# A spiking-attention and FFN layer on one core: unread matmuls between two value products and ahead of later transposed bins, and three bins moved behind scores 5, 7 and 9

## The chip, the cores and the metric

The kernel runs on one core of a Trainium2 chip. The metric is the device time of one execution in microseconds. Engines are named as in the profile: PE is TensorE (PEld its weight loads), DVE VectorE, ACT ScalarE, POOL GpSimd, SP SyncE, the engine that issues the loads here.

## The reference

One pre-norm layer over x of shape (2, 1024, 128): attention with 16 heads of width 8 in hyperbolic space, then a gated FFN of width 384. Cut to what is computed per head:

```python
tq, sq = _expmap0_split(q); tk, sk = _expmap0_split(k)
neg_inner = einsum('bhie,bhje->bhij', tq, tk) - einsum('bhid,bhjd->bhij', sq, sk)
dist = arccosh(maximum(neg_inner, 1.0 + 1e-07))
scores = where(causal, -dist ** 2 / sqrt(D), -inf)
attn = softmax(scores) * spike_mask
y = einsum('bhij,bhjd->bhid', attn, v)
...
x = x + (y @ W_out + b_out)
x = x + (silu(xn @ wg.T) * (xn @ wu.T)) @ wd.T
```

## The kernel before

There are 32 units (a batch and a head), in 8 groups of 4. A group is worked through in two half-steps, `(g, 0)` and `(g, 1)`; half-step `(g, h)` takes the square roots and logarithms of units `2h` and `2h+1` of group `g`, and in the same time finishes the two units before them. All engines run hand-written programs of such half-steps (`pe_step`, `act_step`, `dve_step`), most of them in a hardware loop, and meet at semaphores. One unit goes through these stages:

- scores (`scores`, L845, L848): 12 pieces of up to 512 columns, one matmul each, with a mask added by a second one on the eight pieces that touch the diagonal. They use three PSUM banks in turn, so score `i` waits until clamp `i-3` on DVE has read its bank.
- clamps (`clamp`, L620): DVE moves each piece to the buffer `Z` with a lower limit.
- two square roots over the whole unit on ACT (`roots`, L410, L411), their sum on DVE (`add_roots`, L629), the logarithm on ACT (`log`, L406), its square on DVE (`square`, L633). GpSimd builds a diagonal of row minima from the result (L311).
- nine bins (`transposed`): each is four 128x128 transposes (L862) and one or two matmuls that add the diagonal (L870), into one of three PSUM banks in turn. Bin `k` waits until the exponential of bin `k-3` has read its bank; for bins 0 to 2 that is the exponential 6 to 8 of the unit before.
- nine exponentials on ACT (`exps`, L420), one per bin.
- the value product (`values`, L886): 12 matmuls into the one bank `O0`, so the next unit's product waits until DVE has copied this one's (`save`, L640). Then four small matmuls (`summed`, L897) gather the rows in bank `S0`, of which columns 0 to 287 are used. Once in a group, in half-step `(g, 1)`, DVE divides the gathered rows (`normalise`, L653 to L662) before it goes on to its next clamps.

PE's program of one half-step is a fixed list: the 12 scores of unit `2h+1`; the two value products of the units that were finished before, with their sums; nine bins of the first unit under way; the second sum; then the 12 scores of the next half-step's first unit, in which bins 0, 1 and 2 of the second unit under way are put behind the scores named in `BIN_AFTER` (2, 4 and 6); then bins 3 to 8 of that unit. ACT's is: four roots, a table load, exponentials 0 to 5 of the first unit, a logarithm, exponentials 6 to 8, the second logarithm, exponentials 0 to 8 of the second unit, a table load. DVE's is: clamps of unit `2h+1`, square, copy, sum of roots, copy, sum of roots, (in `(g, 1)`) the division, clamps of the next first unit, square.

Of the kernel before, what the change touches and what calls it, by code (L numbers as in the profile page):

```python
# [36 lines left out]
P = 128  # L37
# [16 lines left out]
Z0, T0, O0, S0 = 0, NZB, NZB + NTB, NZB + NTB + 1  # L54
# [9 lines left out]
def width(c, jt):  # L64
    return (4 * c + 4 - max(jt, 4 * c)) * P
# [11 lines left out]
def unit(g, u):  # L77

    return g * U + u


def prev(g, h):

    return [(g, 0), (g, 1)] if h else [(g - 1, 2), (g - 1, 3)]


def prev2(g, h):

    return [(g - 1, 2 * h), (g - 1, 2 * h + 1)]


def after(g, h):

    return [(g + 1, 0), (g + 1, 1)] if h else [(g, 2), (g, 3)]


EXPS = 6
BIN_AFTER = (2, 4, 6)
EPS_LN = 1e-5
ONE_EPS = float(np.float32(1.0 + 1e-7))  # L100
MASKED = 1e35
# [11 lines left out]
def layer(nc, x, w_qkv, b_qkv, w_out, b_out, w_sur, b_sur, threshold, w_gate, w_up, w_down, out):  # L113
    with ExitStack() as ctx:
        def sb(name, shape, dt=fp32):
            return ctx.enter_context(nc.sbuf_tensor(name, shape, dt))

        def sem(name):
            return ctx.enter_context(nc.semaphore(name))
# [23 lines left out]
        ident = sb("ident", [P, P])  # L143
        identb = sb("identb", [P, P], bf16)
        nidentb = sb("nidentb", [P, P], bf16)
        nident = sb("nident", [P, P])
# [13 lines left out]
        PS = ctx.enter_context(nc.psum_tensor("PS", [P, 8, BANK], fp32))  # L160
# [51 lines left out]
        t_ready, p_ready, pv_done, o_saved, den_step, y_norm = (sem(n) for n in (  # L212
            "t_ready", "p_ready", "pv_done", "o_saved", "den_step", "y_norm"))
# [575 lines left out]
        def _(pe):  # L789
            mm = nc.tensor.matmul  # L790


            def transposes(bank, srcs):
                for i, src in enumerate(srcs):
                    last = mm(PS[:, bank, i * P:(i + 1) * P], src, ident[:], is_transpose=True, start=(i == 0), stop=True,
                              skip_group_check=True)
                return last
# [15 lines left out]
            def split_rests(b):  # L813

                for k in range(4):
                    n, s = k // 2, k % 2
                    pe.wait_ge(hat_ready, 2 * b + n + 1)
                    if b:
                        pe.wait_ge(h3_ready, k + 1)
                    transposes(QKV_BANKS[k], [uq[:, NT * b + 4 * n + i, s * C:(s + 1) * C] for i in range(4)]  # L820
                               ).then_inc(hatT_ready, 1)
                for k, part in SPLIT_ORDER:
                    n, s = k // 2, k % 2
                    pe.wait_ge((h1_ready, h2_ready)[part], 4 * b + k + 1)
                    mm(PS[:, QKV_BANKS[k], :], nidentb[:], split[b][:, s, part, n * BANK:(n + 1) * BANK],
                       start=False, stop=True, skip_group_check=True).then_inc((r1_ready, r2_ready)[part], 1)
# [10 lines left out]
            def scores(g, u, i, first=False):  # L837

                (t, c), e, pr, bank = PIECES[i], ROWS * (u % 2), u // 2, Z0 + i % NZB
                w = min((t + 1) * P - c * BANK, BANK)  # L840
                if i == 0:
                    pe.wait_ge(stacks[u], g * NSTK + NSTK)
                if not (first and u * NP + i < NZB):
                    pe.wait_ge(z_used, g * (U * NP) + (u * NP + i + 1 - NZB))
                last = mm(PS[:, bank, 0:w], Qs[e:e + ROWS, pr, t * P:(t + 1) * P],  # L845
                          Ks[e:e + ROWS, pr, c * BANK:c * BANK + w], start=True, stop=True)
                if c == t // 4:
                    last = mm(PS[:, bank, w - P:w], identb[:], maskb[:], start=False, stop=True,  # L848
                              skip_group_check=True)
                last.then_inc(z_ready, 1)  # L850

            def transposed(g, u, k, first=False):

                bank = T0 + k % NTB
                if k == 0:
                    pe.wait_ge(sq_ready, unit(g, u) + 1)
                if not (first and k < NTB):
                    pe.wait_ge(p_ready, unit(g, u) * NB + (k + 1 - NTB))
                o = 0
                for c, jt in BINS[k]:  # L860
                    for t in range(max(jt, 4 * c), 4 * c + 4):
                        mm(PS[:, bank, o:o + P], Z[:, u, OFF[t] + jt * P:OFF[t] + (jt + 1) * P], ident[:],  # L862
                           is_transpose=True, start=(o == 0), stop=True, skip_group_check=True)
                        o += P
                if k == 0:
                    pe.wait_ge(diag_ready, unit(g, u) + 1)
                o = 0
                for c, jt in BINS[k]:
                    w = width(c, jt)
                    last = mm(PS[:, bank, o:o + w], onesb[:], Dg[:, u % 2, max(jt, 4 * c):4 * c + 4, :],  # L870
                              start=False, stop=True, skip_group_check=True)
                    o += w
                last.then_inc(t_ready, 1)

            def values(g, u):

                if u == 0:
                    pe.wait_ge(v_ready, g + 1)
                pe.wait_ge(p_ready, (unit(g, u) + 1) * NB)
                if not (isinstance(g, int) and unit(g, u) == 0):  # L880
                    pe.wait_ge(o_saved, unit(g, u))
                for i, (c, jt) in enumerate(VALUES):
                    k, o = PLACE[c, jt]
                    w, q = width(c, jt), 32 * (jt % 4)
                    v = Vg[:, jt, u, (1 - c) * VW:2 * VW]
                    last = mm(PS[q:q + (1 + c) * VW, O0, BANK - w:BANK], v, PT[:, u % 2, k, o:o + w],  # L886
                              start=(i < 4), stop=True, skip_group_check=True)
                last.then_inc(pv_done, 1)

            def summed(g, u):  # L890

                if u == 0:
                    pe.wait_ge(y_norm, g + 1)
                pe.wait_ge(o_saved, unit(g, u) + 1)
                yt = PS[:, S0, u * NT * VW:(u + 1) * NT * VW].rearrange("p (c i w) -> p c i w", c=2, w=VW)
                for i in range(4):
                    last = mm(yt[:, :, i, :], yS[:, u % 2, i * P:(i + 1) * P], sel[:], start=True, stop=True)  # L897
                last.then_inc(y_summed, 1)


            def y_transposes(b):
                pe.wait_ge(y_norm, QUADS * (b + 1) + 1)
                pe.wait_ge(z_used, G * U * NP)
                for n in range(2):
                    transposes(YT0[b] + n, [Y[:, NT * b + 4 * n + i, :] for i in range(4)]).then_inc(e_yT, 1)
# [37 lines left out]
            def pe_step(g, h, begin=False, first=False, last=False, end=False):  # L943

                if begin:
                    for i in range(NP):
                        scores(g, 0, i, first=True)
                if not end:
                    for i in range(NP):
                        scores(g, 2 * h + 1, i, first=begin)  # L950
                if begin:
                    split_rests(1)
                if not first:
                    values(*prev2(g, h)[0])
                    values(*prev2(g, h)[1])
                    summed(*prev2(g, h)[0])
                if not begin:
                    for k in range(NTB):
                        transposed(*prev(g, h)[0], k, first=first)
                if end:  # L960
                    x_transposes(0)
                elif last:
                    y_transposes(0)
                if not begin:
                    for k in range(NTB, NB):
                        transposed(*prev(g, h)[0], k)
                if not first:
                    summed(*prev2(g, h)[1])
                if last and not end:
                    out_projection(0)  # L970
                for i in range(NP):
                    if not last:
                        scores(*after(g, h)[0], i)
                    if not begin and i in BIN_AFTER:
                        transposed(*prev(g, h)[1], BIN_AFTER.index(i))
                if end:
                    values(*prev(g, h)[0])
                if not begin:
                    for k in range(len(BIN_AFTER), NB):
                        transposed(*prev(g, h)[1], k)  # L980
# [57 lines left out]
```

## Time and profile before

| | us |
|---|---|
| time, median of 3 runs | 788.6 (784.01 to 789.07) |
| span of the profiled execution | 786.3 |
| what lies around the span, median less span | 2.3 |
| DVE busy | 641.4 (82%) |
| ACT busy | 626.7 (80%) |
| PE busy | 624.4 (79%) |
| mean granted clock of TensorE, of 1.00 | 0.822 |

No time of the profiled execution other than its span is at hand, so the median of the runs stands for it; the span lies within the three runs' spread of it. The half-steps fill the span from about 105 to 690 us. A half-step is read here from the start of one first square root on ACT to the next. A granted clock of 1.00 is TensorE's upper level (2.4 GHz), 0.50 its lower (1.2 GHz).

### The profile page before, as it was taken

The numbers are of one execution on the slowest core, as the hardware profiler recorded it, in microseconds if no ns is written. First come the engines' busy times: TensorE is split into PE (matmuls) and PEld (weight loads), VectorE is DVE, ScalarE is ACT, GpSimd is POOL, SyncE is SP. The second block draws the span as 40 slices with busy tenths as digits, with TensorE's granted clock in tenths as the row PEclk, the third lists the DMA queues.
The fourth block names the chain that finished last, engine by engine and source line by source line (L and its number), as shares of the span: only waits on it lengthen the run. The fifth ranks groups of instructions, "written<-read, shape, count | busy, mean of one in ns | idle before, by whom it ended". The sixth has DMA issues, their size and how long they took to land.

```text
span 786.3 us, 10640 instructions
## 1 busy us (share of the span) xinstructions
PE 624.4 (79%) x3513; PEld 360.5 (46%) x3513; DVE 641.4 (82%) x1161; ACT 626.7 (80%) x482; POOL 120.5 (15%) x75
## 2 busy tenths in 40 slices
PE   2636565978897979888889797979788979868997
PEld 1322223544553536354545363636354535455674
DVE  5887998798979697989896969798989796975152
ACT  2223988799979799999997979999999797983631
POOL 2025005000100030103000301020103010304000
PEclk9856556789869799798986979979898697987999
DMA  4004330000000000000000000000000000000000
GB/s 111 0 0 51 84 107 28 14 14 14 14 15 14 14 15 13 14 13 13 13 13 13 13 10 17 9 18 12 15 13 13 0 1 0 1 1 1 1 25 30
DMA packets 13561, 15.08 MB, mean 19 GB/s; under 512 B 2400, under 2 KB 7904, under 8 KB 13536
## 3 DMA queue, kind: packets, MB, share of 16 engines
q1 hardware_dynamic: 12528, 14.23, 7.0%
q10 hardware_dynamic: 1008, 0.53, 0.3%
q8 instruction: 15, 0.25, 0.1%
q14 instruction: 10, 0.08, 0.0%
HBM read 9.50 MB, written 4.19 MB: 17 GB/s over the span
## 4 chain that ended last, share of the span: by engine, by line
PE 41%; ACT 26%; issue 16%; DVE 15%; DMA 1%; SPq 1%; ACTq 0%; DVEq 0%
PE PS L862 14%; ACT X L410 11%; PE PS L845 7%; ACT Z L411 7%; PE PS L870 6%; DVE Z L620 4%; PE PS L886 4%; DVE Z L633 3%; ACT PT L420 3%; PE PS L848 2%; ACT Z L406 2%; ACT L410 2%; ACT L449 1%; PE PS L928 1%; PE PS L939 1%
## 5 line engine op out<-in xcount | busy, mean ns | idle before, releaser
L620 DVE TENSOR_SCALAR_CACHE_REDUCE Z<-PS 128x512 f32<-128x512 f32 (+3 forms) x384 | 195.1, 554 | 67.1 <-PE PS L848 61.8
L862 PE MATMUL PS<-ident,Z 128*128 128x128 f32 x1152 | 202.7, 305 | 43.1 <-ACT PT L420 43.1
L420 ACT ACTIVATE PT<-PS 128x512 f32<-128x512 f32 x288 | 163.6, 602 | 67.8 <-PE PS L870 61.7
L862 PEld LDWEIGHTS PS<-ident,Z 128*128 128x128 f32 x1152 | 157.0, 159 | 81.3 <-ACT PT L420 42.8
L629 DVE TENSOR_TENSOR Z<-Z,X 128x4616 f32<-128x4616 f32 x32 | 178.6, 5588 | 0.0
L845 PE MATMUL PS<-Ks,Qs 64*128 64x512 bf16 (+3 forms) x384 | 147.8, 415 | 25.9 <-DVE Z L620 21.4
L633 DVE TENSOR_TENSOR Z<-Z 128x4616 f32<-128x4616 f32 x32 | 158.6, 4960 | 0.0
L311 POOL TENSOR_TENSOR Dg<-nident,Z 128x1024 bf16<-128x1024 f32 x32 | 70.0, 2188 | 534.4 <-DVE Z L633 534.4
L886 PE MATMUL PS<-PT,Vg 128*18 128x512 f32 (+7 forms) x768 | 110.3, 615 | 42.1 <-DVE yS L640 42.1
L410 ACT ACTIVATE X<-Z,mhalf 128x4616 f32<-128x4616 f32 x32 | 132.3, 4136 | 12.8 <-DVE Z L624 12.6
L411 ACT ACTIVATE Z<-Z,phalf 128x4616 f32<-128x4616 f32 x32 | 132.1, 4128 | 0.0
L406 ACT ACTIVATE Z<-Z 128x4616 f32<-128x4616 f32 x32 | 129.7, 4057 | 0.0
L870 PE MATMUL PS<-Dg,onesb 128*128 128x512 bf16 (+3 forms) x384 | 122.6, 362 | 0.0
L886 PEld LDWEIGHTS PS<-PT,Vg 128*18 128x18 f32 (+1 forms) x768 | 36.3, 113 | 103.1 <-issue 91.5
L845 PEld LDWEIGHTS PS<-Ks,Qs 64*128 64x128 bf16 x384 | 35.7, 96 | 86.5 <-DVE Z L620 50.1
L848 PE MATMUL PS<-maskb,identb 128*128 128x128 bf16 x256 | 65.0, 254 | 0.0
L848 PEld LDWEIGHTS PS<-maskb,identb 128*128 128x128 bf16 x256 | 25.4, 99 | 61.2 <-issue 51.8
L870 PEld LDWEIGHTS PS<-Dg,onesb 128*128 128x128 bf16 x384 | 41.3, 108 | 1.9
L897 PEld LDWEIGHTS PS<-sel,yS 128*128 128x128 f32 x256 | 31.2, 191 | 14.9 <-issue 14.0
L640 DVE COPY yS<-PS 128x512 f32<-128x512 f32 x32 | 21.8, 681 | 18.4 <-PE PS L886 13.9
L897 PE MATMUL PS<-sel,yS 128*128 128x18 f32 x256 | 33.2, 263 | 0.0
L620 DVE DVE_READ_ACCUMULATOR Z<-PS 128x1 f32 x384 | 31.8, 83 | 0.1
(131 smaller groups left out, 358.3 us busy)
## 6 DMA issues: line engine op xcount, KB each, us to landing
Qs<-qk_parts SPq DMA_DIRECT2D x56, 48.0 KB
Ks<-qk_parts SPq DMA_DIRECT2D x56, 48.0 KB
qk_parts<-Z SPq DMA_DIRECT2D x6, 256.0 KB, 3.9
qk_parts<-PT SPq DMA_DIRECT2D x6, 256.0 KB, 3.2
xres<-in_L_attn_x SPq DMA_DIRECT2D x4, 256.0 KB, 5.6
out<-X SPq DMA_DIRECT2D x4, 256.0 KB, 2.3
Qs<-qk_parts SPq DMA_DIRECT2D x28, 32.0 KB
Ks<-qk_parts SPq DMA_DIRECT2D x28, 32.0 KB
```

The lines of the kernel that those rows point to most:

```text
L406: nc.scalar.activation(Z[:, u, 0:FB], Z[:, u, 0:FB], ACT.Ln).then_inc(log_ready, 1)
L410: nc.scalar.activation(X[:, u % 2, :], Z[:, u, 0:FB], ACT.Sqrt, scale=0.5, bias=mhalf[:])
L411: nc.scalar.activation(Z[:, u, 0:FB], Z[:, u, 0:FB], ACT.Sqrt, scale=0.5, bias=phalf[:]).then_inc(roots_ready, 1)
L420: nc.scalar.activation(PT[:, u % 2, k, :], PS[:, T0 + k % NTB, :], ACT.Exp, scale=-SIGMA).then_inc(p_ready, 1)
L620: nc.vector.tensor_scalar(Z[:, u, own:own + w], PS[:, Z0 + i % NZB, 0:w], ONE_EPS, None, ALU.max, ALU.min, accum_out=Z[:, u, col:col + 1]) ...
L629: nc.vector.tensor_tensor(Z[:, u, 0:FB], Z[:, u, 0:FB], X[:, u % 2, :], ALU.add).then_inc(sum_ready, 1)
L633: nc.vector.tensor_tensor(Z[:, u, 0:FB], Z[:, u, 0:FB], Z[:, u, 0:FB], ALU.mult).then_inc(sq_ready, 1)
L845: last = mm(PS[:, bank, 0:w], Qs[e:e + ROWS, pr, t * P:(t + 1) * P], Ks[e:e + ROWS, pr, c * BANK:c * BANK + w], start=True, stop=True)
L848: last = mm(PS[:, bank, w - P:w], identb[:], maskb[:], start=False, stop=True, skip_group_check=True)
L862: mm(PS[:, bank, o:o + P], Z[:, u, OFF[t] + jt * P:OFF[t] + (jt + 1) * P], ident[:], is_transpose=True, start=(o == 0), stop=True, skip_gr ...
L870: last = mm(PS[:, bank, o:o + w], onesb[:], Dg[:, u % 2, max(jt, 4 * c):4 * c + 4, :], start=False, stop=True, skip_group_check=True)
L886: last = mm(PS[q:q + (1 + c) * VW, O0, BANK - w:BANK], v, PT[:, u % 2, k, o:o + w], start=(i < 4), stop=True, skip_group_check=True)
```

## The change

A function `keep_warm(bank, n)` issues `n` fp32 matmuls of 128x128 by 128x128, the identity by the negative identity, into columns 384 to 511 of a PSUM bank. Nothing reads the result from `S0`; from `O0` the copy takes it along into rows that the gathering matmul multiplies by zero. Eight stand between the two value products of each half-step (in `S0`; in `(g, 0)` behind a wait for an earlier division, which the sum behind them waits for too); four stand ahead of bin 3 of the second unit (in `O0`). The first half-steps have neither the four nor, where they have no value product, the eight. Bins 0, 1 and 2 of the second unit move from behind scores 2, 4 and 6 to behind scores 5, 7 and 9, in every half-step that has both.

```diff
-BIN_AFTER = (2, 4, 6)
+BIN_AFTER = (5, 7, 9)
+IDLE_AT = 3 * P
...
+            def keep_warm(bank, n):
+                for i in range(n):
+                    mm(PS[:, bank, IDLE_AT:IDLE_AT + P], ident[:], nident[:], start=True, stop=True)
...
                 if not first:
                     values(*prev2(g, h)[0])
+                    if h == 0 and not (isinstance(g, int) and g < 1):
+                        pe.wait_ge(y_norm, g)
+                    keep_warm(S0, 8)
                     values(*prev2(g, h)[1])
                     summed(*prev2(g, h)[0])
...
                 if end:
                     values(*prev(g, h)[0])
+                if not begin and not first and not end:
+                    keep_warm(O0, 4)
                 if not begin:
                     for k in range(len(BIN_AFTER), NB):
                         transposed(*prev(g, h)[1], k)
```

On PE, between the two value products of a half-step, there stands before (18 and 9 are rows of the result, the second number its columns):

```order
L886 MATMUL PS<-PT,Vg 9x384
L886 MATMUL PS<-PT,Vg 9x256
L886 MATMUL PS<-PT,Vg 9x128
L886 MATMUL PS<-PT,Vg 18x512 x5
L886 MATMUL PS<-PT,Vg 18x384
```

and after, with every line number one higher:

```order
L887 MATMUL PS<-PT,Vg 9x384
L887 MATMUL PS<-PT,Vg 9x256
L887 MATMUL PS<-PT,Vg 9x128
L905 MATMUL PS<-nident,ident 128x128 x8
L887 MATMUL PS<-PT,Vg 18x512 x5
L887 MATMUL PS<-PT,Vg 18x384
```

The eight new matmuls (L905) stand ahead of the second product, whose first matmul waits for DVE's copy.

On PE, from score 2 of the next first unit on, there stands before (L845 a score, L848 its mask, L862 and L870 a bin):

```order
L845 MATMUL PS<-Ks,Qs 128x384
L848 MATMUL PS<-maskb,identb 128x128
L862 MATMUL PS<-ident,Z 128x128 x4
L870 MATMUL PS<-Dg,onesb 128x512
L845 MATMUL PS<-Ks,Qs 128x512
L848 MATMUL PS<-maskb,identb 128x128
L845 MATMUL PS<-Ks,Qs 128x512
L862 MATMUL PS<-ident,Z 128x128 x4
L870 MATMUL PS<-Dg,onesb 128x384
L870 MATMUL PS<-Dg,onesb 128x128
```

and after, from the same score 2:

```order
L846 MATMUL PS<-Ks,Qs 128x384
L849 MATMUL PS<-maskb,identb 128x128
L846 MATMUL PS<-Ks,Qs 128x512
L849 MATMUL PS<-maskb,identb 128x128
L846 MATMUL PS<-Ks,Qs 128x512
L846 MATMUL PS<-Ks,Qs 128x128
L849 MATMUL PS<-maskb,identb 128x128
L863 MATMUL PS<-ident,Z 128x128 x4
L871 MATMUL PS<-Dg,onesb 128x512
L846 MATMUL PS<-Ks,Qs 128x512
```

Scores 3, 4 and 5 now stand ahead of bin 0, where before they stood behind it and behind the wait for the exponential that it has.

On PE, at the end of the same scores, there stands before:

```order
L845 MATMUL PS<-Ks,Qs 128x256
L848 MATMUL PS<-maskb,identb 128x128
L845 MATMUL PS<-Ks,Qs 128x512
L845 MATMUL PS<-Ks,Qs 128x384
L848 MATMUL PS<-maskb,identb 128x128
L845 MATMUL PS<-Ks,Qs 128x512 x2
L848 MATMUL PS<-maskb,identb 128x128
L862 MATMUL PS<-ident,Z 128x128 x4
L870 MATMUL PS<-Dg,onesb 128x512
```

and after:

```order
L846 MATMUL PS<-Ks,Qs 128x512
L846 MATMUL PS<-Ks,Qs 128x384
L849 MATMUL PS<-maskb,identb 128x128
L863 MATMUL PS<-ident,Z 128x128 x4
L871 MATMUL PS<-Dg,onesb 128x256 x2
L846 MATMUL PS<-Ks,Qs 128x512 x2
L849 MATMUL PS<-maskb,identb 128x128
L905 MATMUL PS<-nident,ident 128x128 x4
L863 MATMUL PS<-ident,Z 128x128 x4
L871 MATMUL PS<-Dg,onesb 128x512
```

Before, five scores (7 to 11) stand between bin 2 and bin 3; after, two scores and the four new matmuls.

## Rows read from the trace of the kernel before

**Rows 1.** Page part 1: busy us, share of the span, instructions.
```profile
PE 624.4 (79%) x3513; PEld 360.5 (46%) x3513; DVE 641.4 (82%) x1161; ACT 626.7 (80%) x482; POOL 120.5 (15%) x75
```

**Rows 2.** Groups by line: shapes, count | busy us, mean ns | idle before, releaser.
```profile
L420 ACT ACTIVATE PT<-PS 128x512 f32<-128x512 f32 x288 | 163.6, 602 | 67.8 <-PE PS L870 61.7
```

**Rows 3.** Half-steps: us, busy PE, PEld, DVE, ACT, POOL (instructions); clock, DMA, GB/s.
```profile
191.39:235.14 43.75, 39.47 (x204) 21.66 (x204) 37.12 (x67) 36.87 (x26) 7.15 (x4) 0.73 0.05 13
235.14:276.54 41.40, 34.69 (x202) 19.81 (x201) 34.75 (x57) 36.67 (x26) 3.38 (x3) 0.84 0.05 14
...
390.43:433.08 42.65, 37.75 (x205) 21.02 (x205) 36.45 (x64) 36.66 (x26) 5.50 (x3) 0.76 0.05 12
433.08:474.48 41.40, 34.65 (x202) 19.87 (x201) 35.38 (x60) 36.67 (x27) 6.78 (x4) 0.84 0.05 13
...
550.99:588.34 37.35, 31.39 (x200) 17.95 (x200) 34.53 (x57) 36.55 (x27) 3.79 (x2) 0.91 0.05 14
588.34:631.03 42.69, 37.79 (x205) 21.05 (x205) 37.07 (x67) 36.66 (x27) 8.93 (x4) 0.76 0.02 6
631.03:672.48 41.45, 34.63 (x202) 19.83 (x201) 34.61 (x57) 36.66 (x26) 3.32 (x3) 0.84 0.00 1
sum 519.16, PE 441.09 PEld 252.01 DVE 454.50 ACT 476.50 POOL 66.25; mean PE 33.93 PEld 19.39 DVE 34.96 ACT 36.65 POOL 5.10
```

**Rows 4.** Timeline of ACT: start, us, instruction, count, [idle before, releaser].
```profile
459.38 4.07 ACT L406 ACTIVATE Z<-Z 128x4616 f32<-128x4616 f32 x1
463.32 1.80 ACT L420 ACTIVATE PT<-PS 128x512 f32<-128x512 f32 x3
468.61 0.60 ACT L420 ACTIVATE PT<-PS 128x512 f32<-128x512 f32 x1 [3.50 <-PE PS L870]
```

**Rows 5.** Timeline of PE, same columns, scores and bins of two half-steps.
```profile
413.56 0.23 PE L845 MATMUL PS<-Ks,Qs 64*128 64x128 bf16 x1
...
414.51 0.23 PE L848 MATMUL PS<-maskb,identb 128*128 128x128 bf16 x1
415.92 1.11 PE L862 MATMUL PS<-ident,Z 128*128 128x128 f32 x4 [1.18 <-ACT PT L420]
...
417.39 0.60 PE L845 MATMUL PS<-Ks,Qs 64*128 64x512 bf16 x1
...
429.67 0.60 PE L862 MATMUL PS<-ident,Z 128*128 128x128 f32 x4
...
430.32 0.60 PE L862 MATMUL PS<-ident,Z 128*128 128x128 f32 x4
...
458.58 0.66 PE L862 MATMUL PS<-ident,Z 128*128 128x128 f32 x4 [1.18 <-ACT PT L420]
```

**Rows 6.** Stretches of 2 us; columns as in Rows 3.
```profile
414.00:416.00 2.00, 0.82 (x5) 0.36 (x5) 1.28 (x7) 2.00 (x3) 0.00 (x0) 0.81 0.00 0
...
454.00:456.00 2.00, 2.00 (x19) 1.84 (x18) 0.91 (x1) 2.00 (x2) 0.00 (x0) 1.00 0.00 0
...
440.00:442.00 2.00, 0.63 (x3) 0.00 (x0) 2.00 (x1) 2.00 (x2) 0.00 (x0) 1.00 0.26 69
```

**Rows 7.** Timeline of PE: a second value product and its wait.
```profile
326.98 4.17 PE L886 MATMUL PS<-PT,Vg 128*18 128x512 f32 x24 [2.57 <-DVE yS L640]
```

**Rows 8.** Chain that ended last: eight fp32 matmuls of 128x128, two records each.
```profile
755.20 1.78 PE PS L912 x16
```

**Rows 9.** Timeline of DVE: a fourth clamp in (g, 0), a third in (g, 1).
```profile
418.26 0.69 DVE L620 TENSOR_SCALAR_CACHE_REDUCE Z<-PS 128x512 f32<-128x512 f32 x1 [2.91 <-PE PS L848]
...
458.34 0.55 DVE L620 TENSOR_SCALAR_CACHE_REDUCE Z<-PS 128x384 f32<-128x384 f32 x1
```

**Rows 10.** Timeline of ACT: exponentials behind a value product, and in the first half-steps.
```profile
147.17 0.60 ACT L420 ACTIVATE PT<-PS 128x512 f32<-128x512 f32 x1 [3.50 <-PE PS L870]
...
332.96 3.79 ACT L420 ACTIVATE PT<-PS 128x512 f32<-128x512 f32 x6 [0.54 <-PE PS L870]
```

## The prediction

> **What bounds the kernel now.** I read the page's first part, then the groups by line, then the half-steps as windows, then the timelines of one slow half-step. The first part shows no single bound: DVE is busy 641.4 us and ACT 626.7 of 786.3 [rows 1]. The groups show what ACT waits for: 61.7 us before exponentials, all for the last matmul of a bin [rows 2]. The windows show where. The 13 half-steps from 153 to 672 us take 519.16 us together, and ACT is busy for 36.65 us in each, whatever its length [rows 3]. The best takes 37.35 us; six take 41.4 to 43.75 us, at a mean granted clock of 0.73 to 0.84 against 0.91 in the best [rows 3]. So the floor is ACT's own program, about 37.35 us, and what lies above it is TensorE being late with bins. Those six hold 253.34 - 6 x 37.35 = 29.2 us of that.
>
> The slow half-step from 433.08 shows how. ACT ends its second logarithm and exponentials 0 to 2 at 465.1 and then waits 3.50 us, until bin 3 is there at 468.61 [rows 4]. Before that TensorE had done its first three scores and stood 1.18 us for the exponential that frees bin 0's bank, which began at 458.58 in this half-step and at 415.92 in the one from 390.43 [rows 5]. In the latter the clock fell in just that hole: 0.81 on average from 414 to 416 us, with TensorE busy for 0.82 of 2 us [rows 6]. Then a bin takes 415.92 to 417.39, 1.47 us, where at full clock bins follow each other every 0.65 us (429.67, 430.32) [rows 5]. DVE stands too: its fourth clamp waited 2.91 us for score 3, which was queued behind bin 0 [rows 9].
>
> **The change part by part.** I work against the span of 786.3 us; the median of the runs is 2.3 us above it, and I subtract the sum from the median.
>
> *Bins behind scores 5, 7, 9, in half-steps (g, 0).* Here DVE comes to its clamps as soon as the scores come. Three scores took 413.56 to 414.74 [rows 5], so three more take about 1.2 us more and end near 415.9, which is when bin 0 may start anyway, since its bank comes free at 415.9 [rows 5]. The hole of 1.18 us is filled at no cost, DVE's 2.91 us of waiting go, and two scores in place of five stand between bin 2 and bin 3. I take it that the clock does not fall in a hole that is filled. Bounds: nothing, if the clock falls all the same, or all that these half-steps have above the best. Of the six long half-steps those of this kind begin at 235.14, 390.43 and 631.03: (41.40 + 42.65 + 41.45) - 3 x 37.35 = 13.45 us [rows 3]. I take it all, since the best half-step is of the same kind. Term: -13.45.
>
> *The same, in half-steps (g, 1).* Here DVE does the division first, so that its third clamp begins at 458.34 and ends at 458.9 [rows 9]. Score 5 waits for it. Bin 0 now stands behind score 5 and begins at about 459.5 instead of 458.58: the hole stays, and the bin is 0.9 us later. Followed at half clock: 459.5, three bins of 1.47, three pairs of scores of about 1.1 (an estimate: a pair is 0.8 at full clock by the three scores above, and at most double), the four new matmuls of 1.78 (next part), bin 3 with 1.47, together 470.5, 1.9 us later than the 468.61 of now. On the other side the four raise TensorE's work right ahead of bin 3, so the clock can rise there and the bins behind it be quicker, 0.65 instead of about 1.3 each. Bounds for each: 1.9 us longer, or all 4 to 6 us gone. I take 41.8 us a slow half-step of this kind, against 43.75, 41.40 and 42.69 now [rows 3]. Term: 125.4 - 127.84 = -2.4.
>
> *Four matmuls ahead of bin 3.* Eight matmuls of this size and type took 1.78 us at full clock [rows 8], so four take 0.89 us, and at half clock up to 1.78. In (g, 0) at full clock they lie in TensorE's wait for exponential 0. In (g, 1) at full clock: 459.5, three bins of 0.65, three pairs of 0.8, 0.89 and bin 3 with its end (0.85) give 465.6, while ACT is through with exponentials 0 to 2 at 465.1 [rows 4]: 0.5 us late. Three fast half-steps of this kind: +1.5. They wait for nothing; bins 3 to 8 are queued behind them, and ACT waits for those.
>
> *Eight matmuls between the products.* TensorE waits 2.57 us there for DVE's copy [rows 7], and 1.78 us of new work is hidden in that wait at full clock; at half clock it is up to 3.56 us, 1.0 us too long. The clock is back at 1.00 in that gap in the slow half-step (440 to 442 us, TensorE busy for 0.63 of 2) [rows 6]. The price is thus between 0 and +1.0 us a half-step, and I take 0. The gain: one second product ran at half clock, 4.17 us [rows 7], and ACT then waited 0.54 us for the first bins [rows 10]; two half-steps have that. Term: -1.1. The added wait in (g, 0) is for a division of half a group before, which the sum behind it waits for anyway: no cost. If it did cost, the second product, the sums and the first bins are what is queued behind it.
>
> *The first half-steps* get the moved bins alone. ACT waits 3.50 us there as well [rows 10]; there is no division, so I count 3.0 of it. Term: -3.0. The last ones have no scores among the bins: 0.
>
> Sum: -13.45 - 2.4 + 1.5 - 1.1 - 3.0 = -18.5 us; 788.6 - 18.5 = **770 us**.
>
> A rule that speaks against this. While TensorE did nothing but bins and a few sums (454 to 456 us) the granted clock stayed at 1.00 [rows 6]; a bin is half transposes and half ordinary matmuls by columns. The Trainium skill, "TensorE: Matmul & The Clock Gate", Part 4 (PE-mode transpose), says that a transpose "doesn't count as PE-busy the same way". By that, a stretch of scores and bins would count for less than it seems, the (g, 0) half-steps could stay slow, and the sum would lose its first term: 783.5 us. The row speaks against the rule in a strict form, but cannot part the two halves of a bin.
>
> **The rivals.**
> *All half-steps become fast.* If the clock holds in (g, 1) too, 13 half-steps of 37.35 and 37.85 in turn make 13 x 37.6 = 488.8 against 519.16, and with the first ones -33.4: 755 us. For it: the new matmuls stand at both places where TensorE stands or crawls. Against: the hole in (g, 1) stays.
>
> *The clock falls as before.* Then the slow (g, 0) half-steps start bins no earlier and carry 1.78 us of new work ahead of bin 3, less the 1.18 us hole: +0.6 each; the (g, 1) ones come out 1.9 us longer to 1 us shorter; the rest about cancels. 789 us, no change. For it: in the half-step from 433.08 scores and bins ran back to back after 458.58 and the clock fell there too [rows 4, 5].
>
> *Every half-step becomes slow.* Mechanism: the four matmuls and the later bins put bin 3 behind the end of exponential 2. That decides once bin 3 ends more than about 0.5 us after it: a half-step longer than the best meets its clock falls at another place, and at half clock none of the 1.78 us is hidden. 13 x 41.8 = 543.4, +24: 813 us. For it: seven half-steps that are fast today have their bins 0.65 us apart with nothing to spare in (g, 1). Against: in (g, 0) nothing comes later.
>
> **How the numbers follow.** Forecast 0.47, all fast 0.20, clock as before 0.21 (with the rule above), all slow 0.12. A measurement of this kernel can tell about 1% from no change: 780.7 to 796.5 us. Faster by over 1%: the forecast less 0.03 for its upper end, all of the second, 0.02 of the third, 0.66. Within 1%: 0.19 and 0.03, 0.22. Slower: 0.12. The range goes from 754, just under the case in which all become fast, to 791, just over the unchanged clock; it leaves out the slow case and a little at the lower end.
>
> **What would show it.** Right: in the windows of the half-steps those of kind (g, 0) at 37.3 to 38 us with a clock of 0.9; ACT's waits for bins down from 61.7 to about 45 us; DVE's wait for score 3 gone in (g, 0); the eight matmuls ending before DVE's copy. Wrong: bin 3 awaited by ACT in (g, 0) half-steps; the second product starting later after the copy than now; a clock of 0.8 or less in (g, 0); or slow half-steps all gone, (g, 1) included.

## The result and the profile after

The changed kernel takes 765.1 us in the median of four runs (762.71 to 768.36), against 786.3 us for the kernel before: ratio 0.973, 95% interval 0.968 to 0.978. The forecast was 770. The profiled execution has a span of 763.7 us, 22.6 less than before. One of the four executions of experiment 5 (768.5 us) fell in a slower state at a lower clock and is left out of its median below.

The first part of the page after (busy us, share of the span, instructions) answers to [rows 1]:

```profile
PE 640.6 (84%) x3865; PEld 385.3 (50%) x3865; DVE 640.8 (84%) x1161; ACT 625.7 (82%) x482; POOL 122.7 (16%) x75
```

ACT and DVE do the same work as before and TensorE 16 us more. So the gain is waiting that went, not work. The groups by line (busy us, mean ns, idle before and its releaser) show whose. All line numbers are one higher than before:

```profile
L421 ACT ACTIVATE PT<-PS 128x512 f32<-128x512 f32 x288 | 162.7, 602 | 46.9 <-PE PS L871 40.0
L887 PE MATMUL PS<-PT,Vg 128*18 128x512 f32 (+7 forms) x768 | 116.7, 630 | 11.0 <-DVE yS L641 11.0
```

ACT waits 40.0 us for bins, against 61.7 [rows 2]. The half-steps (columns as in [rows 3]) show where that went. They are of kind (g, 0) and (g, 1) in turn, and the first row shown is a (g, 0), as are those from 381.98 and 614.10:

```profile
149.04:190.12 41.08, 39.03 (x228) 23.43 (x228) 35.38 (x59) 36.66 (x27) 5.16 (x3) 0.79 0.05 14
190.12:228.04 37.92, 35.05 (x224) 21.07 (x223) 34.61 (x58) 36.55 (x27) 5.72 (x3) 0.86 0.05 15
228.04:265.03 36.99, 34.60 (x228) 20.81 (x227) 35.06 (x59) 36.54 (x26) 4.33 (x3) 0.91 0.06 15
265.03:304.94 39.91, 36.61 (x224) 21.57 (x223) 34.61 (x58) 36.66 (x26) 6.30 (x4) 0.83 0.05 14
...
381.98:418.97 36.99, 33.16 (x226) 20.56 (x225) 34.47 (x57) 36.54 (x27) 3.44 (x3) 0.95 0.05 14
418.97:458.82 39.85, 36.42 (x224) 21.50 (x223) 34.75 (x58) 36.65 (x27) 6.49 (x4) 0.83 0.04 13
...
572.81:614.10 41.29, 38.15 (x226) 22.55 (x225) 35.54 (x60) 36.65 (x26) 7.54 (x4) 0.79 0.03 7
614.10:651.08 36.98, 33.13 (x225) 20.57 (x225) 34.33 (x57) 36.53 (x26) 3.38 (x3) 0.95 0.00 1
sum 502.04, PE 460.78 PEld 278.09 DVE 453.75 ACT 475.70 POOL 69.58; mean PE 35.44 PEld 21.39 DVE 34.90 ACT 36.59 POOL 5.35
```

Six of the seven (g, 0) half-steps take 36.98 or 36.99 us; five of the six (g, 1) take 39.85 to 41.29. The 13 take 502.04 us together, 17.1 less than before: 14.4 of it in (g, 0) (277.4 to 263.0 by the sums of the windows) and 2.7 in (g, 1) (241.75 to 239.04).

In the (g, 0) half-step from 381.98 TensorE's timeline (start, us, instruction, count, [idle before, releaser]) has no hole behind its third score any more; the old one is in [rows 5]:

```profile
406.24 0.39 PE L846 MATMUL PS<-Ks,Qs 64*128 64x512 bf16 x1
...
406.71 0.47 PE L846 MATMUL PS<-Ks,Qs 64*128 64x512 bf16 x2
407.12 0.23 PE L849 MATMUL PS<-maskb,identb 128*128 128x128 bf16 x1
407.48 0.66 PE L863 MATMUL PS<-ident,Z 128*128 128x128 f32 x4
...
411.45 1.11 PE L905 MATMUL PS<-nident,ident 128*128 128x128 f32 x8
412.88 0.66 PE L863 MATMUL PS<-ident,Z 128*128 128x128 f32 x4 [0.33 <-ACT PT L421]
```

Each fp32 matmul leaves two records, so `x8` are four matmuls. Scores 3 to 5 now run where TensorE stood, and DVE's 2.91 us of waiting [rows 9] are gone with them. At 412.88 it is TensorE that waits for ACT's exponential ahead of bin 3. ACT waits for nothing; its nine exponentials of the second unit run in one stretch:

```profile
412.21 5.44 ACT L421 ACTIVATE PT<-PS 128x512 f32<-128x512 f32 x9
```

In the (g, 1) half-step that follows, the division still holds DVE, so the hole is still there. The same view, of its scores and bins:

```profile
444.01 0.60 PE L846 MATMUL PS<-Ks,Qs 64*128 64x512 bf16 x1 [0.73 <-DVE Z L621]
...
445.49 1.06 PE L863 MATMUL PS<-ident,Z 128*128 128x128 f32 x4
...
451.85 1.11 PE L905 MATMUL PS<-nident,ident 128*128 128x128 f32 x8
452.79 0.60 PE L863 MATMUL PS<-ident,Z 128*128 128x128 f32 x4
```

and of ACT there, which ends its second logarithm (L407) and then waits twice:

```profile
445.25 4.07 ACT L407 ACTIVATE Z<-Z 128x4616 f32<-128x4616 f32 x1
449.19 1.11 ACT L421 ACTIVATE PT<-PS 128x512 f32<-128x512 f32 x2
451.35 0.60 ACT L421 ACTIVATE PT<-PS 128x512 f32<-128x512 f32 x1 [1.05 <-PE PS L871]
453.64 3.86 ACT L421 ACTIVATE PT<-PS 128x512 f32<-128x512 f32 x6 [1.70 <-PE PS L871]
```

Stretches of 2 us (columns as in [rows 3]) show the granted clock: first across the filled hole of the (g, 0), then around the hole of the (g, 1).

```profile
407.00:409.00 2.00, 1.87 (x13) 1.03 (x13) 1.63 (x7) 2.00 (x4) 0.00 (x0) 1.00 0.00 0
...
443.00:445.00 2.00, 1.27 (x5) 0.47 (x5) 1.58 (x8) 2.00 (x4) 0.00 (x0) 0.76 0.00 0
445.00:447.00 2.00, 2.00 (x9) 0.97 (x8) 1.39 (x6) 2.00 (x2) 0.00 (x0) 0.50 0.00 0
...
449.00:451.00 2.00, 2.00 (x10) 1.08 (x9) 1.18 (x4) 1.30 (x3) 0.00 (x0) 0.53 0.00 0
451.00:453.00 2.00, 2.00 (x16) 1.36 (x15) 1.31 (x4) 0.60 (x1) 0.00 (x0) 1.00 0.00 0
```

In this (g, 0) half-step the clock holds there (it fell to 0.81 at that place before [rows 6]), and so it does in six of the seven. In the first one, from 149.04, it fell although only 0.22 us of the hole are left there; it was at 0.50 from 175 to 183 us, and ACT waited 3.56 us for bin 3. In the (g, 1) half-step it drops to its lower level, 1.2 GHz, around the hole and is back near 451, shortly before bin 3.

Between the two value products, TensorE's timeline after:

```profile
427.51 2.05 PE L905 MATMUL PS<-nident,ident 128*128 128x128 f32 x16
429.50 2.75 PE L887 MATMUL PS<-PT,Vg 128*18 128x512 f32 x24
```

DVE's copy that the second product waits for runs from 428.53 for 0.68 us, so the eight lie in that wait but for the last 0.3 us. The product takes 2.75 us. The 4.17 of the one in [rows 7] was one of three long ones (4.17 to 4.43 us) in the 13 half-steps before, where the others took about 2.73; after, two of 4.43 are left, in the half-steps from 381.98 and 614.10, where TensorE still waits 2.3 us for the copy.

### The profile page after: what moved, and what is told of

Read it like the earlier page. It is cut to its first block, busy times and chain, and to the rows that moved or that the text cites. A ratio compares the mean times of both kernels' runs of the same rounds, so it can differ in the third digit from the quotient of the medians.

```text
span 763.7 us, 11344 instructions
## 1 busy us (share of the span) xinstructions
PE 640.6 (84%) x3865; PEld 385.3 (50%) x3865; DVE 640.8 (84%) x1161; ACT 625.7 (82%) x482; POOL 122.7 (16%) x75
## 4 chain that ended last, share of the span: by engine, by line
PE 40%; ACT 28%; issue 15%; DVE 14%; DMA 1%; SPq 1%; ACTq 0%; DVEq 0%
ACT X L411 13%; PE PS L863 13%; ACT Z L412 7%; PE PS L871 6%; PE PS L846 6%; PE PS L887 3%; ACT PT L421 3%; DVE Z L634 3%; ACT L411 2%; DVE Z L621 2%; PE PS L849 2%; PE PS L905 2%; PE PS L898 2%; PE PS L934 1%; PE PS L945 1%
## 5 line engine op out<-in xcount | busy, mean ns | idle before, releaser
L863 PE MATMUL PS<-ident,Z 128*128 128x128 f32 x1152 | 187.7, 289 | 36.7 <-ACT PT L421 36.0
L863 PEld LDWEIGHTS PS<-ident,Z 128*128 128x128 f32 x1152 | 146.0, 150 | 61.7 <-ACT PT L421 41.0
L846 PE MATMUL PS<-Ks,Qs 64*128 64x512 bf16 (+3 forms) x384 | 136.4, 398 | 22.9 <-DVE Z L621 18.7
L407 ACT ACTIVATE Z<-Z 128x4616 f32<-128x4616 f32 x32 | 129.7, 4057 | 0.0
L887 PE MATMUL PS<-PT,Vg 128*18 128x512 f32 (+7 forms) x768 | 116.7, 630 | 11.0 <-DVE yS L641 11.0
L871 PE MATMUL PS<-Dg,onesb 128*128 128x512 bf16 (+3 forms) x384 | 115.6, 344 | 0.0
L846 PEld LDWEIGHTS PS<-Ks,Qs 64*128 64x128 bf16 x384 | 33.3, 96 | 78.4 <-DVE Z L621 51.7
L905 PEld LDWEIGHTS PS<-nident,ident 128*128 128x128 f32 x352 | 44.5, 203 | 17.1 <-issue 17.1
L905 PE MATMUL PS<-nident,ident 128*128 128x128 f32 x352 | 49.2, 292 | 0.0
L871 PEld LDWEIGHTS PS<-Dg,onesb 128*128 128x128 bf16 x384 | 39.8, 104 | 1.9
```

The costliest lines, as they stand in the source:

```text
L407: nc.scalar.activation(Z[:, u, 0:FB], Z[:, u, 0:FB], ACT.Ln).then_inc(log_ready, 1)
L905: mm(PS[:, bank, IDLE_AT:IDLE_AT + P], ident[:], nident[:], start=True, stop=True)
```

## The experiments

The theory at the start: the moved bins fill the hole in (g, 0), the clock holds there, and that is the gain. The rival: the unread matmuls keep the clock, and the new order alone does little. Edits are shown against the changed kernel; times are medians with the ratio to the kernel before in the same session.

**1. The moved bins alone**, without either group of new matmuls.

```diff
-                    if h == 0 and not (isinstance(g, int) and g < 1):
-                        pe.wait_ge(y_norm, g)
-                    keep_warm(S0, 8)
...
-                if not begin and not first and not end:
-                    keep_warm(O0, 4)
```

> The three bins moved behind scores 5, 7 and 9, and none of the new matmuls. Theory (the moved bins fill the hole of 1.18 us in the (g, 0) half-steps, and with it the clock holds there): (g, 0) half-steps at 37 to 37.5 us, (g, 1) ones at 39 to 42 us, in all 763 to 772 us. Rival (the new matmuls hold the clock, the moved bins only lengthen the way to bin 0 of the (g, 1) half-steps): (g, 0) half-steps of 41 us are back, 780 to 792 us.

Measured: 757.7 us, ratio 0.964 [0.957, 0.972]. That is below the theory's interval, and by the medians the order alone gives more than the whole change (the intervals overlap). The theory's detail for (g, 0) held only in part: four of the seven take 36.97 to 37.07 us and three 37.83 to 41.05. Its (g, 1) half-steps take 38.4 us in the mean (36.98 to 39.36), against 39.8 after.

**2. The new matmuls alone**, at the old places of the bins.

```diff
-BIN_AFTER = (5, 7, 9)
+BIN_AFTER = (2, 4, 6)
```

> All twelve new matmuls a half-step, the bins behind scores 2, 4 and 6 as before. Theory: the hole of 1.18 us stays in every half-step, the clock falls in it, and 0.9 to 1.8 us of new work stand ahead of bin 3: 780 to 795 us, long half-steps in both kinds. Rival: the matmuls hold the clock by themselves, 760 to 770 us.

Measured: 810.4 us, ratio 1.031 [1.022, 1.039]: slower than the theory had it. All 13 half-steps are long (39.07 to 44.00 us). One of them as a window:

```profile
531.01:571.98 40.97, 37.37 (x226) 22.15 (x225) 35.27 (x60) 36.66 (x26) 7.20 (x4) 0.83 0.05 13
```

The hole behind the third score is back in twelve of them, and the clock fell at it in all twelve. TensorE's timeline in one, then the clock around it:

```profile
515.54 1.11 PE L863 MATMUL PS<-ident,Z 128*128 128x128 f32 x4 [1.18 <-ACT PT L421]
```

```profile
513.00:515.00 2.00, 1.36 (x9) 0.70 (x8) 1.29 (x6) 2.00 (x2) 0.00 (x0) 1.00 0.00 0
515.00:517.00 2.00, 1.46 (x5) 0.85 (x5) 0.00 (x0) 2.00 (x4) 0.00 (x0) 0.51 0.00 0
```

ACT waits 3.06 us for bin 3 there. The time is close to that of the rival "every half-step becomes slow" (813 us), though without the later bins that it counted in. Unread matmuls at these two places, ahead of the hole and behind it, did not keep the clock.

**3 and 4. The moved bins with one group of new matmuls each**: the eight alone, and the four alone.

```diff
-                if not begin and not first and not end:
-                    keep_warm(O0, 4)
```

> Moved bins and the eight matmuls between the value products, without the four ahead of bin 3. Theory: the eight are hidden in the wait for DVE's copy and are worth about 1 us in all; 762 to 770 us, the (g, 1) half-steps up to 1 us shorter or longer by where the clock comes back. Rival (the four bring the clock back ahead of bin 3): (g, 1) half-steps at 41 to 43 us, 772 to 782 us.

> Moved bins and the four matmuls ahead of bin 3, without the eight. Theory: as the whole change but for the eight, 764 to 770 us; second value products of 4.2 us come back where the clock falls in the gap, with ACT waiting about 0.5 us behind some of them. Rival (the eight set where the clock falls later in the half-step): 775 us or more.

Measured, in the session of 1 and 2: with the eight 756.3 us, ratio 0.964 [0.957, 0.972]; with the four (the lines of the eight taken out instead) 761.5, ratio 0.971 [0.964, 0.979]. Both beat their expectation. Beside experiment 1 the eight change the median by -1.4 us and the four by +3.8; the intervals overlap, so neither sign is settled. What the eight do shows in the second products: in experiment 1 five of the 13 take 4.43 us, in experiment 3 none takes more than 2.75. All value products together are busy for 124.6 us in experiment 1 and 116.7 in experiment 3.

**5. Three scores in the hole, but the old distance to bin 3.** Is it the filled hole that counts, or that fewer scores stand between bin 2 and bin 3?

```diff
-BIN_AFTER = (5, 7, 9)
+BIN_AFTER = (5, 6, 7)
```

with no new matmuls, as in 1.

> Bins 0 to 2 behind scores 5, 6 and 7, no new matmuls. The hole ahead of bin 0 is filled as in the run with the moved bins alone, but four scores stand between bin 2 and bin 3 instead of two. Theory (it is the filled hole that counts, since the clock then holds): 755 to 763 us, as with 5, 7 and 9. Rival (what counts is that fewer scores stand between bin 2 and bin 3): 770 to 785 us.

Measured: 758.3 us, ratio 0.965 [0.958, 0.971]. The theory's interval held. The half-steps are in the mean as long as those of experiment 1 (37.91 and 38.41 us in the mean for the two kinds, 37.94 and 38.42 there).

**6. The hole kept, the rest moved.** Bin 0 stays behind score 2; bins 1 and 2 move. No new matmuls.

```diff
-BIN_AFTER = (5, 7, 9)
+BIN_AFTER = (2, 7, 9)
```

> Bin 0 stays behind score 2, bins 1 and 2 behind scores 7 and 9, no new matmuls. The hole of 1.18 us ahead of bin 0 stays in every half-step, but only two scores stand between bin 2 and bin 3. Theory: the clock falls in the hole, 778 to 792 us, both kinds of half-steps with long ones at 41 us or more. Rival: 755 to 768 us.

Measured: 801.1 us, ratio 1.021 [1.015, 1.026]: about 2% slower than the kernel before, more than the theory had it, and the rival is out. The hole is there in twelve of the 13 half-steps, and in all twelve the clock fell at it or within 3 us. The hole, and the clock across it:

```profile
423.14 0.66 PE L863 MATMUL PS<-ident,Z 128*128 128x128 f32 x4 [1.18 <-ACT PT L421]
```

```profile
422.00:424.00 2.00, 0.86 (x6) 0.55 (x6) 0.56 (x3) 2.00 (x5) 0.00 (x0) 1.00 0.00 0
...
426.00:428.00 2.00, 2.00 (x9) 1.16 (x9) 1.00 (x6) 2.00 (x2) 0.00 (x0) 0.50 0.00 0
```

The 13 half-steps take 530.61 us here, 496.12 in experiment 1. Where bin 0 stands decides here; moving bins 1 and 2 alone doesn't help.

**7. The hole of (g, 1) made shorter by DVE.** On top of 3, DVE does the division behind its clamps, where it can.

```diff
-                if h and not first:
+                if h and not first and last:
                     normalise(g - 1)
...
+                if h and not first and not last:
+                    normalise(g - 1)
```

> Moved bins and the eight, without the four; DVE's division of (g, 1) half-steps stands behind the clamps instead of ahead of them. Theory (the division keeps a hole in TensorE ahead of score 3 in the (g, 1) half-steps, in which the clock falls): nearly all half-steps at 37 us, 742 to 752 us. Rival (the (g, 1) half-steps are a little longer because DVE has the division to do at all, wherever it stands): 753 to 760 us.

Measured: 753.5 us, ratio 0.959 [0.954, 0.964]. That is 1.5 us above the theory's interval and just inside the rival's. The (g, 1) half-steps do as the theory says (37.40 in the mean, 38.1 in experiment 3), but two (g, 0) take 40.02 and 39.51. It doesn't part the two by itself.

**8. The hole of (g, 1) filled.** On top of 3, four unread matmuls stand behind score 2 in (g, 1), and none ahead of bin 3.

```diff
+                    if h and i == 2 and not first and not last:
+                        keep_warm(O0, 4)
...
-                if not begin and not first and not end:
-                    keep_warm(O0, 4)
```

> Moved bins and the eight; the four matmuls stand behind score 2 of (g, 1) half-steps, in the hole that the division leaves, instead of ahead of bin 3. Theory (unread matmuls help where TensorE would stand and cost where it is waited for): the four cost nothing there and the clock holds more often, 745 to 757 us. Rival (the four cost their own 0.9 us wherever they stand): 762 to 768 us, as in the whole change.

Measured: 747.0 us, ratio 0.951 [0.945, 0.957], in the theory's interval and the fastest by the medians. All six (g, 1) half-steps take 36.98 us, and two of the (g, 0) are over 38. A (g, 1) and the sum:

```profile
408.45:445.43 36.98, 34.44 (x226) 20.78 (x226) 35.87 (x65) 36.53 (x26) 7.73 (x4) 0.91 0.05 14
...
sum 484.09, PE 439.64 PEld 264.38 DVE 453.63 ACT 475.00 POOL 70.48; mean PE 33.82 PEld 20.34 DVE 34.90 ACT 36.54 POOL 5.42
```

TensorE's timeline in that half-step has no idle time behind score 2, ACT's none from the logarithm on, and the clock holds; one view a fence:

```profile
432.61 1.11 PE L905 MATMUL PS<-nident,ident 128*128 128x128 f32 x8
433.65 0.39 PE L846 MATMUL PS<-Ks,Qs 64*128 64x512 bf16 x1
```

```profile
434.74 4.07 ACT L407 ACTIVATE Z<-Z 128x4616 f32<-128x4616 f32 x1
438.68 5.44 ACT L421 ACTIVATE PT<-PS 128x512 f32<-128x512 f32 x9
```

```profile
433.00:435.00 2.00, 2.00 (x15) 1.30 (x14) 2.00 (x10) 2.00 (x5) 0.00 (x0) 1.00 0.00 0
```

**9. The old order, with its hole filled.** Does the order matter, or only that something runs in the hole? Bins behind scores 2, 4, 6; five unread matmuls behind score 2 in every half-step that has the hole, no others.

```diff
-BIN_AFTER = (5, 7, 9)
+BIN_AFTER = (2, 4, 6)
...
+                    if i == 2 and not begin and not first and not last:
+                        keep_warm(O0, 5)
```

> Bins behind scores 2, 4 and 6 as before; five unread matmuls (1.1 us at full clock) behind score 2, in the hole of 1.18 us ahead of bin 0, in both kinds of half-steps, and no others. Theory (what fills the hole does not matter, only that TensorE works in it): 755 to 768 us, (g, 0) half-steps mostly at 37 to 38 us although DVE still waits for score 3. Rival (the earlier scores and the time that DVE wins by them make the gain): 778 to 795 us.

Measured: 758.5 us, ratio 0.967 [0.960, 0.975]; half-steps of 37.34 to 38.47 us, with the clock at 1.00 across the place of the hole in all 13. The theory's time held and the rival is out; of the (g, 0) half-steps three take 37.35 to 37.42 us and four 38.15 to 38.47, so "mostly at 37 to 38" was a little low. DVE still waits for its fourth clamp, and that costs little: most half-steps take 37.35 us, not 36.98.

```profile
404.62 0.69 DVE L621 TENSOR_SCALAR_CACHE_REDUCE Z<-PS 128x512 f32<-128x512 f32 x1 [1.96 <-PE PS L849]
```

So what fills the hole matters little. The scores do it without adding work.

**10. Eight instead of four ahead of bin 3**, the rest as in the whole change: if the four cost their own time, eight cost twice that.

```diff
-                    keep_warm(O0, 4)
+                    keep_warm(O0, 8)
```

> The whole change with eight matmuls instead of four ahead of bin 3. Theory (they cost their own time where ACT waits for bin 3): another 0.9 us in each (g, 1) half-step, and in (g, 0) ones the 0.3 us that TensorE still waits there are gone and some 0.6 us become visible: 772 to 782 us. Rival (what four cost comes from where the clock falls, not from their time): within 4 us of the whole change, 761 to 769 us.

Measured: 756.5 us, ratio 0.966 [0.957, 0.976]: neither, and not slower than with four. ACT does wait for them in (g, 1), 0.91 us, and four of the six take 37.9 us:

```profile
443.67 3.86 ACT L421 ACTIVATE PT<-PS 128x512 f32<-128x512 f32 x6 [0.91 <-PE PS L871]
```

```profile
410.94:448.84 37.90, 33.55 (x231) 21.45 (x233) 35.31 (x60) 36.55 (x26) 7.18 (x4) 0.95 0.05 14
```

Their direct price is there, about 0.9 us above the 36.98 of experiment 8. But the mean clock is 0.95 in five of the six, where after the change those of this kind have 0.79 to 0.87, though most have the same hole of 0.73 us in both.

**11. The filled (g, 1) hole without the eight**: experiment 8 without the lines of the eight.

```diff
-                    if h == 0 and not (isinstance(g, int) and g < 1):
-                        pe.wait_ge(y_norm, g)
-                    keep_warm(S0, 8)
```

> Moved bins and the four matmuls in the hole of the (g, 1) half-steps, without the eight between the value products. Theory: the eight are worth 1 us or so beside moved bins, so 746 to 752 us. Rival (the eight are what lets the clock come back early in each half-step): 756 us or more.

Measured: 755.1 us, ratio 0.961 [0.954, 0.969]. It lies between the two expectations, nearer the rival's. Beside experiment 8 the eight look worth some 8 us, but the intervals overlap: not settled.

**12. The whole change and the filled (g, 1) hole together.** If the four ahead of bin 3 hurt only through the clock that falls in the hole, they should be nearly free once it is filled.

```diff
+                    if h and i == 2 and not first and not last:
+                        keep_warm(O0, 4)
```

> The whole change and, besides, the four matmuls in the hole of the (g, 1) half-steps. It parts what the four ahead of bin 3 cost by their own time from what they cost by the clock. Theory (with the hole filled the clock holds, and then the four cost only what of their 0.9 us ACT waits for, up to 0.5 us in a (g, 1) half-step): 747 to 753 us, (g, 1) half-steps at 37.0 to 37.6. Rival (the four spoil the clock wherever the half-step has its hole, filled or not): (g, 1) half-steps at 39 us or more again, 758 to 768 us.

Measured: 751.8 us, ratio 0.957 [0.951, 0.964]. Two half-steps in a row, (g, 1) and (g, 0):

```profile
412.56:449.63 37.07, 34.72 (x234) 21.51 (x233) 35.22 (x60) 36.54 (x26) 7.18 (x4) 0.91 0.05 14
449.63:487.64 38.01, 35.67 (x226) 21.36 (x225) 34.51 (x57) 36.55 (x26) 3.80 (x3) 0.87 0.05 14
```

The (g, 1) take 37.07 us with the four, 36.98 without: 0.1 us is what they cost of themselves. The theory held for (g, 1) and for the whole time. The (g, 0) are all at 38.0, a microsecond longer, at a lower clock. Their program is that of the (g, 0) half-steps after the change, and none has a hole of more than 0.22 us at this place, yet in all seven the clock fell there. In the one from 374.55:

```profile
398.00:400.00 2.00, 1.93 (x10) 0.84 (x9) 1.81 (x7) 2.00 (x3) 0.00 (x0) 1.00 0.00 0
400.00:402.00 2.00, 1.94 (x7) 0.98 (x7) 0.92 (x6) 2.00 (x4) 0.00 (x0) 0.52 0.00 0
```

So a filled hole does not hold the clock in every case.

## Why the prediction was right or wrong

The direction and the size of the whole held: 18.5 us were forecast, 21.2 measured by the medians and 22.6 by the spans. Part of that is luck, as two terms below missed in opposite directions. By the terms of the sum, against the spans:

- **Moved bins in (g, 0), -13.45.** Measured -14.4. The three long ones gave -14.5 (125.50 to 110.96 us), by the mechanism that the prediction gave: hole filled, clock held, bin 3 there in time. Experiments 6 and 9 show it from both sides. Three others gave -2.9, as the floor is 36.98 and not 37.35; the prediction took the best half-step of before for ACT's own program. The first lost 3.0 (38.07 to 41.08): there bin 3 was awaited by ACT at a mean clock of 0.79, two signs that the prediction had named for being wrong.
- **Moved bins and the four in (g, 1), -2.4 + 1.5 = -0.9.** Measured -2.7, the sum of two misses that nearly cancel: the three long ones gave -8.8 (127.84 to 119.06 us) where -2.4 was forecast, and the three short ones lost 6.1 (113.91 to 119.98) where 1.5 was forecast. That the hole stays was right, and bin 0 begins 0.24 us behind the second logarithm's start, where it had begun 0.80 ahead of it [rows 4, 5]: 1.04 later, for a forecast of 0.9. The step that failed is the walk at half clock all the way, by which bin 3 would come 1.9 us later. In the half-step shown its exponential begins 8.39 us behind that logarithm's start, against 9.23 before: 0.84 earlier. The clock was back near 451, and the four took 0.94 us (451.85 to 452.79), not 1.78.
- **The four as a cost of their own time.** The prediction charged 0.5 us to each fast (g, 1). Experiment 12 puts that at 0.1 where the hole is filled, and in experiment 4 three (g, 1) half-steps with the four take 36.98 to 37.00. What the four go along with is a clock that falls in more (g, 1) half-steps: after the change five of six are over 39.8 us, in experiment 4 (the four alone) three of six are over 40, in experiment 1 (neither) none is over 39.4 and in experiment 3 (the eight alone) none over 39. Whether their total price is nothing or some 9 us (765.1 after, 756.3 in experiment 3, in different sessions: ratios 0.973 [0.968, 0.978] and 0.964 [0.957, 0.972]) is not settled.
- **The eight, -1.1.** In their place they cost nothing, as taken: TensorE's wait for the copy falls from 42.1 to 11.0 us in the groups. They took 2.0 us (427.51 to 429.50), not 1.78, and ended just behind the copy. The prediction counted two long second products before; the trace has three, and two are left after. The gain is not told apart from zero in experiments 1 and 3.
- **First half-steps, -3.0.** Measured -3.4 (46.49 to 43.10 us between two roots); ACT's 3.50 us there [rows 10] became 1.66, and its two shorter waits behind it (0.68 and 0.40) went. The other 2.1 us of the span lie before and behind all half-steps (0.9 and 1.2), where nothing had been forecast.

The prediction's largest fault is of another kind. It priced the parts beside each other and not each alone: by the runs the order is worth about 30 us alone (experiment 1), where the terms of the sum gave it some 19 (13.45, 2.4 and 3.0), and the new matmuls without it cost 22 (experiment 2).

The rival in which all half-steps become fast (755) did not come with this change, but with another edit (experiment 8, 747), where the four stand in the hole that it named. Of the rival "the clock falls as before" the (g, 1) half-steps show a part.

The rule that spoke against the change can be judged in part. After the change scores and bins ran nearly back to back from 407 to 411 us and the granted clock stayed at 1.00. The Trainium skill, "TensorE: Matmul & The Clock Gate", Part 4 (PE-mode transpose), says of transposes that they don't count as TensorE being busy in the same way; by that the (g, 0) half-steps could have stayed slow, at 783.5 us. Six of the seven did not, so in a strict form the rule is out here. But once the clock had fallen, scores and bins did not bring it back soon. In the kernel before, in the half-step from 390.43, TensorE did nothing else from 416 to 428 us, without a pause, and the clock stayed at 0.50:

```profile
416.00:418.00 2.00, 2.00 (x7) 0.94 (x7) 0.00 (x0) 2.00 (x3) 0.00 (x0) 0.50 0.00 0
...
426.00:428.00 2.00, 2.00 (x9) 1.48 (x8) 1.97 (x4) 0.60 (x1) 0.00 (x0) 0.50 0.15 33
```

Whether transposes count for less there is not told apart by these runs.

Open is what besides the hole decides. The prediction read that the clock fell in just that hole. In the kernel before, ten of the 13 half-steps have a hole of 1.18 or 1.27 us ahead of the second unit's bin 0. At it the clock fell in the six long ones, and it stayed at 1.00 in the other four. One of these is the best half-step, from 550.99; its bin 0, then the clock across the hole:

```profile
576.49 0.66 PE L862 MATMUL PS<-ident,Z 128*128 128x128 f32 x4 [1.18 <-ACT PT L420]
```

```profile
576.00:578.00 2.00, 1.51 (x8) 0.77 (x8) 0.12 (x1) 2.00 (x4) 0.00 (x0) 1.00 0.00 0
```

So a hole makes a fall likely (all 24 half-steps that have it in experiments 2 and 6, none of 13 with it filled in experiment 9), but it is neither enough by itself nor needed (experiment 12). Open is also why four ahead of bin 3 go with longer (g, 1) half-steps than none or eight do. In experiment 10 the clock stayed at 1.00 over the same hole of 0.73 us at which it fell after the change. What the engine does just ahead of the hole was not varied by itself. The Trainium skill, "TensorE: Matmul & The Clock Gate", Part 1 (The HAM clock gate), says that the chip watches the engine in a free-running window, so that the same kernel shows different numbers of slow matmuls from run to run. The traces agree in so far as (g, 0) half-steps of one program kept the clock in six of seven cases after the change and lost it in seven of seven in experiment 12; no run here shows where a hole lies in such a window.

## What to carry to other kernels

When an engine stands for about a microsecond in the middle of a stretch that another engine waits for, look first for work that is due anyway and waits behind the hole: letting three scores run there gave 3.6% (experiment 1) with no added work. Unread matmuls paid most inside such a hole (experiments 8 and 9); behind it, ahead of a matmul that someone awaits, they brought no gain that these runs show, and without the new order the time grew by 3% (experiment 2). Test each part of such a change by itself, since the parts can have opposite signs under one good total.

## What was not expected of the hardware

- Half-steps repeat to a hundredth of a microsecond in some kernels: 40.97 us in experiment 2, and 37.07 and 38.01 in turn in experiment 12, while others wander between 36.98 and 41.7 (experiment 4) with nothing in the program that differs. A small edit may so move the time either way: by the medians of their sessions none, four and eight ahead of bin 3 give 756.3, 765.1 and 756.5 us (the intervals overlap).
- The clock was at half behind a hole of only 1.18 us: in experiment 6 TensorE was busy for 0.86 of 2 us at 422 to 424, with a clock of 1.00, and had 0.50 at 426 to 428, though it was busy all the time by then. The same hole left the clock at 1.00 in four half-steps of the kernel before.
